# Fusion-transformer layer with eight routed experts: accumulating load and third weight load in two pieces, router one unit forward, drain in another order

**Trace summary.** The page is one execution under the profiler, slowest core; times in us unless marked ns, Lnnn a source line. Parts: engine busy times, 40 slices in busy tenths (PEclk is TensorE's granted clock), DMA queues, the critical chain, the costliest instruction groups (busy, mean ns, idle before and its releaser), DMA issues. The chain is left out here.

```text
span 736.0 us, 15380 instructions
## 1 busy us (share of the span) xinstructions
PE 597.2 (81%) x4518; PEld 502.6 (68%) x4519; DVE 408.4 (55%) x1174; ACT 304.1 (41%) x959; POOL 282.0 (38%) x390
## 2 busy tenths in 40 slices
PE   0840579969979996999999845389999999999991
PEld 0740466757657774777776645389999999999991
DVE  0452345845755885576887455235555555555551
ACT  1300114633533664444565421045555555555550
POOL 5031300220452375264556476313333333333332
PEclk9985577995976999667999975699999999999997
DMA  9664772483563557555637553313222222222221
GB/s 263 217 157 118 136 159 69 116 179 84 84 160 92 125 146 140 146 94 141 169 91 160 141 99 88 89 33 45 43 43 43 43 43 43 43 43 43 43 23 16
DMA packets 81802, 73.74 MB, mean 100 GB/s; under 512 B 16858, under 2 KB 73778, under 8 KB 81698
## 3 DMA queue, kind: packets, MB, share of 16 engines
q1 hardware_dynamic: 54840, 52.66, 27.3%
q0 software_dynamic: 25536, 19.66, 18.3%
q10 hardware_dynamic: 1376, 0.82, 0.6%
HBM read 45.42 MB, written 16.55 MB: 84 GB/s over the span
## 5 line engine op out<-in xcount | busy, mean ns | idle before, releaser
L1454 POOL DMA_INDIRECT out_rows<-work,gate_row x52 | 90.3, 1737 | 168.7 <-DVE work L1296 83.0
L850 ACT ACTIVATE probs<-pT 89x356 f32<-89x356 f32 x192 | 88.6, 464 | 151.3 <-PE pT L588 151.2
L1129 DVE TENSOR_REDUCE mx<-pS 89x2 f32<-89x356 f32 x192 | 96.1, 520 | 73.3 <-PE pS L574 71.8
L753 PE MATMUL pV<-experts,vboth 128*128 x624 | 111.2, 327 | 0.9 <-DVE work L1291 0.9
L574 PE MATMUL pS<-kdiag,qpack 96*89 96x356 f32 x192 | 78.4, 412 | 36.4 <-DMA kdiag<-qk_lo 27.1
L753 PEld LDWEIGHTS pV<-experts,vboth 128*128 128x128 f32 x624 | 100.4, 190 | 2.2 <-issue 1.5
L1283 DVE TENSOR_TENSOR vboth<-stage_s 128x384 f32<-128x384 f32 x104 | 58.1, 559 | 56.3 <-ACT stage_s L940 56.3
L1373 POOL DMA_INDIRECT slots<-slot_rows,rowi x64 | 63.3, 990 | 27.8 <-issue 25.9
L588 PE MATMUL pT<-qpack,kdiag 98*89 98x178 f32 x384 | 72.1, 281 | 1.1 <-DMA qpack<-mT 0.4
L930 ACT COPY xn2T<-pX 128x128 f32<-128x128 f32 x52 | 13.9, 267 | 134.4 <-PE pX L727 134.4
L574 PEld LDWEIGHTS pS<-kdiag,qpack 96*89 96x89 f32 x192 | 36.6, 193 | 46.5 <-DMA kdiag<-qk_lo 28.7
(11 more groups left out here) (243 smaller groups left out, 1283.7 us busy)
## 6 DMA issues: line engine op xcount, KB each, us to landing
xs<-slots SPq DMA_DIRECT2D x52, 97.0 KB, 1.9
experts<-in_L_ffn_w_fast SPq DMA_DIRECT2D x8, 576.0 KB
stage_s<-in_L_ffn_w_slow SPq DMA_DIRECT2D x8, 576.0 KB, 11.2
experts<-in_L_ffn_h_fast POOLq DMA_DIRECT2D x8, 576.0 KB, 20.3
qpack<-qk_hi SPq DMA_DIRECT2D x32, 133.5 KB, 3.1
kdiag<-qk_hi SPq DMA_DIRECT2D x64, 66.8 KB, 3.0
experts<-in_L_ffn_w_fast SPq DMA_DIRECT2D x8, 384.0 KB
stage_s<-in_L_ffn_w_slow SPq DMA_DIRECT2D x8, 384.0 KB
```

Of the source, the lines that this page charges most:

```text
L753: last = mm(pV[:, 0:C], hid[par][:, k * 128:(k + 1) * 128], experts[:, bass.ds(ew, 1), c0:c0 + C].rearrange("p a w -> p (a w)"), start=(k ...
L850: sc.activation(probs[:, u % UR].rearrange("p h t -> p (h t)"), pT[u % 2][0:HT, 0:2 * T], ACT.Exp).then_inc(ex_ok[u % UR], 1)
L1129: v.tensor_reduce(mx[:, :, pp, a], pS[u % 2][0:HT, 0:2 * T].rearrange("p (h t) -> p h t", h=2), AX.X, ALU.max).then_inc(mx_ok[u % UR], 1)
L1454: g.indirect_dma_start(out, bass.IndirectOffsetOnAxis(ap=gate_row[r][:, 1:2].bitcast(U32), axis=0), ygate[r % 2], None, compute_op=ALU.add ...
```

**Starting point.**

| what | us |
|---|---|
| median of 3 executions (746.29 to 756.41) | 754.45 |
| the profiled execution's own time | 737.77 |
| its span | 736.0 |
| TensorE matmul busy | 597.2 (81%) |
| VectorE busy | 408.4 (55%) |
| ScalarE busy | 304.1 (41%) |
| GpSimd busy | 282.0 (38%) |

**Computes.**

```python
h = concat([tok(x), txt], axis=1)                      # 16 x 178 x 192
h = h + attn(layernorm(h))                             # 12 heads of 16
# expert block on flat_x = layernorm(h), 2848 tokens
logits = x @ router_w.T + biases + 0.02 * unit(x @ probe_w.T) @ unit(router_emb).T + 0.1 * energy - 0.1 * fatigue
g, idx = top_k(logits, 2); gates = softmax(g)
for each expert e:                                     # 8 experts
    W1 = w_fast1 + m_gate1 * w_slow1 + h_fast1         # 192 x 768
    W2 = w_fast2 + m_gate2 * w_slow2 + h_fast2         # 768 x 192
    y  = square(relu(flat_x @ W1 + b1)) @ W2 + b2
    out += gates_full[:, e:e+1] * y
h = h + out
```

**Modification.**

- The accumulating load of an expert (h_fast) is issued in two pieces, up and down, with their own semaphores, and so is the load of w_slow; tables by step say when each piece is issued and when VectorE combines it. The last expert is combined after the table of tiles. The first accumulating load goes ahead of a GpSimd power that waits for VectorE, and the load of w_fast for expert 1 goes behind the score transfers of step 0 instead of ahead of the work of step -1.
- kdiag has its head index outside the pair index, so that the runs written per partition grow from 178 to 534 elements (712 to 2136 bytes).
- The router's operations move one unit forward in each step, and the output projection with them.
- In the last steps GpSimd's order is written out by step; the ranks of the last pair but one are formed early in step 18. Half of the padding stores go to ScalarE's queue.
- Warming matmuls stay in steps 17 and 18 and behind the last scatter; those of steps 19 to 21 go.

```diff
-        kdiag = [sb(f"kdiag{i}", [98, PAIRS, 2, T], F32R) for i in range(NBUF)]
+        kdiag = [sb(f"kdiag{i}", [98, 2, PAIRS, T], F32R) for i in range(NBUF)]
...
-        WARM_FILL, WARM_DRAIN = 22, 14
+        EARLY = B + 2
+        WARM_FILL, WARM_ROWS, WARM_OUT, WARM_RANK, WARM_TABLE, WARM_LOAD = 22, {}, 0, 0, 0, 14
...
-        def weight_turn(s, off):
-
-            e, r = divmod(s - off, 3)
-            return e if r == 0 and 0 < e < E else None
-
-        FAST, HEBB, UP, DOWN = -5, -3, -1, 0
+        FAST_AT = {0: 1, 2: 2, 4: 3, 7: 4, 10: 5, 13: 6, 15: 7}
+        HEBB_UP_AT = {1: 1, 3: 2, 5: 3, 8: 4, 11: 5, 14: 6, 16: 7}
+        HEBB_DOWN_AT = {2: 1, 4: 2, 6: 3, 9: 4, 12: 5, 15: 6, 17: 7}
+        SLOW_UP_AT = {1: 1, 3: 2, 6: 3, 9: 4, 12: 5, 15: 6, 18: 7}
+        SLOW_DOWN_AT = {2: 1, 4: 2, 7: 3, 10: 4, 13: 5, 15: 6, 18: 7}
+        UP_AT = {0: 0, 2: 1, 5: 2, 8: 3, 11: 4, 14: 5, 16: 6}
+        DOWN_AT = {1: 0, 3: 1, 6: 2, 9: 3, 12: 4, 15: 5, 17: 6}
...
-                            sp.dma_start(k[32 * g + 16 * a:32 * g + 16 * a + 16, :, a, :].rearrange(
-                                "x (w c) t -> x w c t", w=2).bitcast(F32),
-                                tile[64 + 32 * a:96 + 32 * a].bitcast(F32)).then_inc(done, 16)
+                            sp.dma_start(k[32 * g + 16 * a:32 * g + 16 * a + 16, a].rearrange(
+                                "x (w c) t -> x w (c t)", w=2).bitcast(F32),
+                                tile[64 + 32 * a:96 + 32 * a].rearrange("x c t -> x (c t)").bitcast(F32)).then_inc(done, 16)
...
-            for e in range(E):
+            for e in range(E // 2):
                 row = sp.value_load(tabi[0:1, 2 * BLOCKS + e:2 * BLOCKS + e + 1], min_val=0, max_val=E * CAP)
                 sp.dma_start(slots_dram[bass.ds(row, 128), :], empty[:]).then_inc(pad_done, 16)
...
-                    if u == 4 and on(r0):
+                    if u == 3 and on(r0):
+                        keep_warm(WARM_ROWS.get(s, 0))
                         pe.wait_ge(xn2_ok, n(r0))
...
-                    if s > B and 4 <= u < 10:
+                    if s in (B + 1, B + 2) and 4 <= u < 10:
                         keep_warm(1)
...
+            for e in range(E // 2, E):
+                row = act.value_load(tabi[0:1, 2 * BLOCKS + e:2 * BLOCKS + e + 1], min_val=0, max_val=E * CAP)
+                sc.dma_start(slots_dram[bass.ds(row, 128), :], empty[:]).then_inc(pad_done, 16)
...
+            combine_up_wait(E - 1)
+            expert_part(0, E - 1)
+            expert_part(1, E - 1)
+            combine_down(E - 1)
             stage_up(0, 0)
             stage_up(1, 1)
...
             pool.wait_ge(g_pre, 2)
-            pool.wait_ge(v_pre, PRE_SS)
-            g.tensor_tensor(r_sc[:, 1:2], r_sc[:, 0:1], powers[0:E, 2:3], ALU.pow).then_inc(g_pre, 1)
...
+            def hebb_up(e):
+
+                if e > 1:
+                    pool.wait_ge(up_prep, e - 1)
                 pool.wait_ge(fast_in[e % 2], 48 * turns(e, 2))
                 settle(pool)
-                for dst, src in expert_loads(expert(e), h_fast1, h_fast2, e):
-                    pool.dma_start(dst, src, accum_op=ALU.add).then_inc(hebb_in, 16)
+                for dst, src in expert_loads(expert(e), h_fast1, h_fast2, e)[0:2]:
+                    pool.dma_start(dst, src, accum_op=ALU.add).then_inc(hebb_up_in[e % 2], 16)
...
+                elif s == B + 3:
+                    scatters(0, 4)
+                    rsqrt2(B - 1)
+                    scatters(4, 8)
+                    probe_norms(r0)
+                elif s == B + 4:
+                    count_before()
+                    slot_tokens()
+                    slot_gates()
+                else:
+                    scatters(0, 8)
...
-            load_hebb(0)
+            hebb_up(0)
+            hebb_down(0)
+            pool.wait_ge(v_pre, PRE_SS)
+            g.tensor_tensor(r_sc[:, 1:2], r_sc[:, 0:1], powers[0:E, 2:3], ALU.pow).then_inc(g_pre, 1)
```

More of the change, by code:

```diff
@@ L221, in build_program @@
         s_emb_st, s_hd, s_zero, s_dummy = (sem(n) for n in ("s_emb_st", "s_hd", "s_zero", "s_dummy"))
[L222 removed]
+        slow_up_in, slow_down_in = sem("slow_up_in"), sem("slow_down_in")
+        hebb_up_in, hebb_down_in = sems("hebb_up_in", 2), sems("hebb_down_in", 2)
         fast_in = sems("fast_in", 2)
@@ L460, in step @@
                     sp.wait_ge(g_pre, PRE_G)
[L461 to L466, removed]
+                e = SLOW_UP_AT.get(s)
                 if on(e):
@@ L469, in step @@
                     load_slow(e, slice(0, 2), slow_up_in)
+                e = SLOW_DOWN_AT.get(s)
+                if on(e):
                     sp.wait_ge(down_prep, e)
                     load_slow(e, slice(2, 3), slow_down_in)
+                e = FAST_AT.get(s)
+                if on(e):
+                    if e > 1:
+                        sp.wait_ge(hebb_down_in[(e - 2) % 2], 16 * turns(e - 2, 2))
+                        sp.wait_ge(hebb_up_in[(e - 2) % 2], 32 * turns(e - 2, 2))
+                    load_fast(e)
             run_steps(step)
             sp.wait_ge(tab_ok, 1)
-            for e in range(E):
+            for e in range(E // 2):
                 row = sp.value_load(tabi[0:1, 2 * BLOCKS + e:2 * BLOCKS + e + 1], min_val=0, max_val=E * CAP)
@@ L587, in scores_t @@
                     for hh in range(2):
-                        last = mm(pT[u % 2][0:HT, hh * T:(hh + 1) * T], kdiag[bk % NBUF][0:98, p, hh, a * HT:(a + 1) * HT],
+                        last = mm(pT[u % 2][0:HT, hh * T:(hh + 1) * T], kdiag[bk % NBUF][0:98, hh, p, a * HT:(a + 1) * HT],
                                   qpack[bk % NBUF][0:98, p, :], start=True, stop=True)
@@ L671, in step @@
                         project_v(u - 5)
-                    if u == 6 and on(r0):
+                    if u == 5 and on(r0):
                         pe.wait_ge(x2T_ok, n(r0))
@@ L682, in step @@
                         tr(pS[0][0:2 * NH, 0:HT], mx[:].rearrange("p h k a -> p (h k a)"), ident[0:HT, 0:HT]).then_inc(mT_ps, 1)
-                    if u == 8 and on(r1):
+                    if u == 7 and on(r1):
+                        if s == EARLY:
+                            ranks(k)
+                            keep_warm(WARM_OUT)
+                            pe.wait_ge(rank_ok, k)
                         pe.wait_ge(o_ok, n(r1))
@@ L696, in step @@
                         transpose_rows(pX, xn).then_inc(xT_ps, 1)
-                    if s > B and 4 <= u < 10:
+                    if s in (B + 1, B + 2) and 4 <= u < 10:
                         keep_warm(1)
[L699 to L708, removed]
+                    if u == 10 and on(k) and s != EARLY:
+                        if s == LAST - 1:
+                            keep_warm(WARM_RANK)
+                        ranks(k)
                 if on(bk):
@@ L868, in step @@
                                           bias=bqk[:, i:i + 1]).then_inc(qk_hi_ok, 1)
-                    if u == 5 and on(r0):
+                    if u == 4 and on(r0):
                         act.wait_ge(x2T_ps, n(r0))
@@ L874, in step @@
                         sc.copy(xn2T[0:CT, 1, :], pV[0:CT, T:2 * T]).then_inc(x2T_ok, 1)
-                    if u == 4 and on(k):
+                    if u == 5 and on(k):
                         slot_channels(0)
+                    if u == 6 and on(r0):
+                        act.wait_ge(rt_ps, n(r0))
+                        if r0 >= 2:
+                            act.wait_ge(lin_ok, r0 // 2)
+                        sl = slice(2 * (r0 % 2), 2 * (r0 % 2) + 2)
+                        sc.copy(rt[:, sl, :], p_route().rearrange("p (a r) -> p a r", a=2)).then_inc(rt_cp, 1)
                     if u == 6 and on(pr):
@@ L1061, in norm_aggregate, with expert_part, combine_up_wait, combine_down @@
                 v.bn_aggr(mv[b % 2][:, 1, :], st[b % 2][:, 1, :]).then_inc(mv_sem, 1)
+            def expert_part(i, e):
+                rows, cols = ((slice(0, 128), slice(0, H)), (slice(0, 128), slice(H, H + HH)), (slice(0, 128), slice(UPC, WCOLS)))[i]
+                gate = mg[rows, i // 2, e:e + 1]
+                ins = v.scalar_tensor_tensor(expert(e)[rows, cols], stage_s[rows, cols], gate, expert(e)[rows, cols], ALU.mult, ALU.add)
+                if i == 0:
+                    v.tensor_copy(expert(e)[:, H + HH:UPC], b1_cols[:, e, :])
+                if i:
+                    ins.then_inc(up_prep if i == 1 else down_prep, 1)
+            def combine_up_wait(e):
+                dve.wait_ge(hebb_up_in[e % 2], 32 * turns(e, 2))
+                dve.wait_ge(slow_up_in, 32 * e + 32)
+                if e == 0:
+                    dve.wait_ge(s_sm, 16 * small_loads)
+            def combine_down(e):
+                dve.wait_ge(hebb_down_in[e % 2], 16 * turns(e, 2))
+                dve.wait_ge(slow_down_in, 16 * e + 16)
+                expert_part(2, e)
             def step(s):
@@ L1121, in route, with gate, rows_of_pair @@
```

(168 more changed lines are left out.)

68 lines of the change are left out of this document (21 added, 47 removed).

**After the run.** New time over old: 1.0545, so slower.

| | kernel before | changed kernel |
|---|---|---|
| median, us | 750.37 (738.66 to 756.41) | 782.17 (779.88 to 787.52) |
| span of the profiled execution, us | 736.0 | 785.7 |
| start to the first transposed maxima | 98.3 | 95.0 |
| from there to the last transposed maxima (15 steps) | 305.5 | 359.8 |
| from there to the first matmul of the tiles | 72.2 | 71.5 |

The changed kernel is slower: ratio 1.0545, 95% interval 1.0411 to 1.0679 (ratios leave disturbed runs out, so that they can differ from the quotient of two medians). The split uses the moments at which ScalarE writes the transposed score maxima of an image (mT), one per step. Fill, drain and tiles moved by 3.4 us or less; the loss, 54.2 us between the two profiled executions, lies in the steps.

What follows compares the result with a forecast made beforehand. The prediction took TensorE as busy at full clock from 500 us on and unchanged, so gains came from fill, steps and drain: 6 + 9 + 8 = 23 us from 754.45, about 731 us, range 714 to 747.

Steps and rivals of the forecast that it cites:

- 6 us in the fill: Fill: most of VectorE's 6.3 us wait for the first accumulating expert load goes, about 6 us.
- 9 us in the steps: Steps: a third of TensorE's 27.1 us of waits for kdiag goes through the new layout, about 9 us.
- 8 us in the drain: Drain: padding stores shared by two engines, last norm some 4 us earlier; together about 8 us.
- the rest of a step is set by matmuls and stays: Steps: beyond a third of the kdiag waits, about 9 us, step time is matmul-bound and does not change.
- The strongest rival named beforehand: Steps: weight loads crowd kdiag's queues, TensorE's clock falls, 27.1 us of waits double, about 767 us; slower by over 2% 0.06.

**Why the prediction was wrong.**

Forecast were 731 us, faster, as the sum of 6 us in the fill, 9 us in the steps and 8 us in the drain. Measured were 782.17 us against 750.37, ratio 1.0545 (1.0411 to 1.0679). A step is the stretch from one image's transposed score maxima to the next image's; 15 are counted, and one is called low when TensorE's mean granted clock in it is below 0.75.

**The main cause.** The kernel before issued each expert's accumulating load whole, in 5 of the 15 steps, 7 to 15 us ahead of the next maxima. The changed kernel issues it in two pieces and in the middle of GpSimd's work for a step, from 3.6 us ahead of the maxima to 0.9 us behind them. So in 12 of 15 steps such a load is in flight just when the transposed score maxima, two transfers of 4.2 KB each, cross to the tile that the next step's first matmuls read. Where the DMA engines were nearly idle (mean busy share 0.14) they were there within 2.9 us and no matmul waited; beside a load (share 0.41 to 1.16) TensorE waited in 11 of the 12 steps, until 3.8 to 7.9 us after the maxima were written. TensorE waited 22.9 us for them in all, 0.4 us before. Behind such pauses its granted clock fell from 1.00 to 0.50, from 2.4 to 1.2 GHz, for much of the step: 11 of 15 steps were low and took 26.3 us instead of 17.6, where the kernel before had 5 such steps. With the load moved to the end of GpSimd's work from the 4th step on, and nothing else changed, the wait fell to 5.6 us, all of it in the steps that were left as they were, and the time to 757.89 us (ratio 1.017): 24 of the 32 us. What the two pieces would cost in the load's old place was not tried.

**The price is the clock's.** With eight warming matmuls ahead of that wait, and the loads left where they were, the changed kernel took 724.32 us in one run, with 13 of 15 steps at 0.89 to 1.00, though every step then carried up to 2 us of idle work. The same warming in the kernel before lifted its 5 low steps too and cost about what it gave, 736.63 us (ratio 0.9949, 0.9893 to 1.0005). So with the clock held in both, the changed kernel was not the slower: it lost by the clock that it let fall.

**The order of the projection takes part, but not alone.** The router's way one unit forward put the output projection, some 2 us of matmuls, ahead of the transposition of the maxima, and shortened the time that the transfer has. Put back behind it alone, the kernel took 763.33 us; with the load moved as well, 759.67 us, no better than with the load moved alone. In the kernel before, the same order by itself made only 2.4 us of waits for the maxima (760.66 us in one run). This fits a late transfer and a short way that make the same pause, so that taking away either takes most of it away; it is argued from these four times and not shown step by step.

**Step by step.** The fill was to give 6 us, by doing away with a wait of VectorE for the first accumulating load, and gave 3.4 us: that wait of 6.3 us went, but VectorE then waited 10.6 us for rows of an image (8.6 before). The wait for the score tile kdiag was to fall by a third and fell from 27.1 to 5.0 us; the new layout by itself gave ratio 0.9895 (0.9811 to 0.998), with 6 us less of that wait, so the rest came with the other parts of the change; which, was not tried. The drain was to give 8 us and gave 0.7 us. The padding stores did leave the chain, and the scatters of the pair before the last did start earlier (32.2 us after the last transposed maxima, 37.2 before), but the last norm was put behind all eight of them instead of five and starts no earlier (44.2 us, 43.2 before); and 5.45 us of warming matmuls now stand on the chain behind the last scatter.

**The step that failed** is the sentence that the rest of a step is set by matmuls and stays. A step has a second transfer at its boundary beside kdiag, that of the maxima. In the kernel before it came in time, or its lateness was covered by a wait for kdiag, so no row of waits showed it, and it had little to spare once loads were put beside it. The forecast also priced a wait at its own length: in the kernel before the four waits for kdiag in the steps, 19.5 us together, stand in four of the five low steps, of some 10 us more each.

The strongest rival named beforehand, weight loads in more pieces that crowd the transfers until TensorE pauses and its clock falls, with 767 us, was the mechanism that came. It was tied to the wrong transfer, and given a chance of 0.06.

**Pages of the Trainium skill.** In "TensorE: Matmul & The Clock Gate", part 1 on the clock gate, the Trainium skill lists two states of the clock, 1.2 and 2.4 GHz, and says that activity releases the throttle. The levels agree with the 2 us stretches here that stand at 0.50 and 1.00; but in the changed kernel's 9th step TensorE was busy, by the trace, for all of 16 us at 0.50, so there activity by itself did not bring the clock back. In "DMA: Bandwidth & Descriptors", under queues, rings and completion order, the Trainium skill says that each DMA engine takes turns between the queues that have work for it; the late arrival of SyncE's small transfers beside GpSimd's load agrees with that, within 2.9 us against 3.8 to 7.9 us, but no run here shows the turns themselves.

**Open.** A rest of 1 to 2% stays with the load moved and the projection put back. The trace of that kernel shows ScalarE held by scatters that now end later (two pauses of 2.9 and 3.1 us on TensorE), VectorE late with maxima, and 8.8 us of waits for kdiag; none was tried by itself. One step of the changed kernel, the 10th, fell to 0.60 without a wait for the maxima (share 0.14); TensorE was busy 3.54 of the 4 us ahead of that fall, and why it fell there was not tried. The kernel before has such a step too, the 11th, at 0.64, with no wait for a transfer.

**What to carry to other kernels.**

Before a large load is given a new place, list the small transfers that cross at each boundary of a pipeline and how long they take from their source to the first reader; one that shows no wait may just be in time. A split load goes out in more steps (here 12 of 15, the whole one 5), so its pieces belong where no such transfer is on its way. Where TensorE's clock has fallen behind short pauses, price a pause at the slower rest of the step, not at its own length, and try filling it with idle matmuls to learn which of the two it is; fill the same place in the kernel before as well, as it may have low steps of its own.

**What the runs showed of the hardware.**

- In the changed kernel a pause of 0.75 to 4.3 us on TensorE at the start of a step went with a step some 9 us longer, most of it at the granted clock 0.50, in ten steps of ten; a wait of 0.2 us left the clock at 1.00. With eight idle matmuls (1.95 us for the lot) ahead of the wait, 13 of 15 steps ran at 0.89 to 1.00.
- Once fallen, the clock stood at 0.50 for 16 us (297 to 313 us of the changed kernel) in which TensorE was busy without a break.
- Two transfers of 4.2 KB each were there within 2.9 us of their source when the DMA engines were nearly idle, 1.63 us of it their issue on SyncE; beside a load on another queue, issued just as promptly, they took 3.8 to 6.4 us.
